# Graph layer with a mixture of experts: the zero fill of token slots in eight pieces among the node tiles, and two products at other places in TensorE's order

## What was changed

The fill of `msrt` leaves ScalarE's queue and becomes eight pieces on SyncE's queue, one behind the load of each of the node tiles 5 to 12. In TensorE's list for an iteration, the gate products of tile n-7 move ahead of n1, and the second half of the sums of tile n moves from the fourth quarter to the third, ahead of n2.

```diff
--- before.py
+++ after.py
@@ -46,6 +46,7 @@
 ROW_AT = [NB * sum(CAPS[:p]) for p in range(PARTS + 1)]
 ROWS = ROW_AT[-1]
 PIECES = 4
+PIECES_M = 8
 LATE = 12
 SUMS = [(p, t) for t in range(NT) for p in (0, 1)] + [(2, t) for t in range(NT)]
 DUE_AT = dict(zip(range(LATE, CHUNKS + 1), (0, 6, 12, 18, 24, 30, 36, 43, 50, 54, 58, 62, 66, 70, 75)))
@@ -437,11 +438,18 @@
                 sp.wait_ge(s["sl_ps"], len(SUMS))
                 sp.dma_start(w1_sb[:, :, :], w1.rearrange("(k p) h -> p k h", p=L)).then_inc(s["ld_w1"], 16)
 
+            def clear_tokens(piece):
+                n0, n1 = (2 * (MSLOTS + 1) * n // PIECES_M for n in (piece, piece + 1))
+                sp.dma_start(msrt.rearrange("(p a) r -> p (a r)", p=L).rearrange("p (n c) -> p n c", c=MREC // 2)[:, n0:n1, :],
+                             zeros[:, 0:MREC // 2].unsqueeze(1).broadcast_to([L, n1 - n0, MREC // 2])).then_inc(s["zfill_m"], 16)
+
             def fused():
                 for t in range(NT):
                     load_last(t)
                     if t == RING:
                         load_w1()
+                    if 0 <= t - RING - 2 < PIECES_M:
+                        clear_tokens(t - RING - 2)
 
             def general():
                 def spill_rows(h, t):
@@ -451,6 +459,8 @@
                                  .rearrange("p h c -> p (h c)")).then_inc(s["sp_ld"], 16)
 
                 load_w1()
+                for piece in range(PIECES_M):
+                    clear_tokens(piece)
                 for t in range(STEP):
                     spill_rows(0, t)
                 with sp.Fori(1, NSUB) as h:
@@ -532,7 +542,7 @@
 
             choose(gp, lambda: roots(NT + 2), general)
 
-            gp.wait_ge(s["zfill_m"], 32)
+            gp.wait_ge(s["zfill_m"], 16 * PIECES_M)
             gp.wait_ge(s["tok_rdy"], 1)
             for t in range(NT):
                 gp.indirect_dma_start(out=msrt[:, :], out_offset=bass.IndirectOffsetOnAxis(ap=mpi[:, t:t + 1], axis=0),
@@ -683,10 +693,6 @@
                     picks(2 * c + 3)
                 for n in due(c):
                     copy_sums(n)
-                if c in (13, 16):
-                    n0 = (MSLOTS + 1) * (c - 13) // 3
-                    act.dma_start(msrt.rearrange("(p a) r -> p (a r)", p=L).rearrange("p (n c) -> p n c", c=MREC // 2)[:, n0:n0 + MSLOTS + 1, :],
-                                  zeros[:, 0:MREC // 2].unsqueeze(1).broadcast_to([L, MSLOTS + 1, MREC // 2])).then_inc(s["zfill_m"], 16)
             act.wait_ge(s["ld_w"], 16 * 15)
 
             def squares(t, par):
@@ -1039,9 +1045,9 @@
 
             def fused():
                 stages((((0, sums(0), 0), (2, up, 0)),
-                        ((3, n1, 0), (7, gate, 0), (6, lift(0), 0), (4, turn_h, 0)),
-                        ((4, n2, 0), (7, logits, 0)),
-                        ((0, sums(1), 0), (6, lift(1), 0), (5, turn_x, 0))))
+                        ((7, gate, 0), (3, n1, 0), (6, lift(0), 0), (4, turn_h, 0)),
+                        ((0, sums(1), 0), (4, n2, 0), (7, logits, 0)),
+                        ((6, lift(1), 0), (5, turn_x, 0))))
 
 
             def spill_sums(c, q):
```

## The computation

```python
x = x + gnn(_layernorm(x), ...)          # below
x = x + ffn(_layernorm(x), ...)

def gnn(x, rbf_r, factor_r, sph_v0, sph_v1, ..., j, i):
    _x = x @ W_down + b_down                                  # 256 -> 64
    l0_pair = _x[j] * rbf_r * factor_r                        # per edge
    agg0 = segment_sum(l0_pair, i)                            # 1 plane
    agg1 = segment_sum(l0_pair[:, None, :] * sph_v1, i)       # 3 planes
    aggh = segment_sum(l0_pair[:, None, :] * sph_v0, i)       # 5 planes
    l0_node = _x * agg0 @ W_up0 + b_up0
    l1_node = sum(square(_x[:, None, :] * agg1 @ W_up1), axis=1)
    lh_node = sum(square(_x[:, None, :] * aggh @ W_uph), axis=1)
    node = concatenate([l0_node, l1_node, lh_node])
    h = silu(_layernorm(node @ W_n1 + b_n1, ln_g, ln_b))
    return h @ W_n2 + b_n2 + x

def ffn(xf, W1, b1, Wg, bg, Wd, bd):
    H = gelu(xf @ W1 + b1)                                    # 256 -> 1024
    probs = softmax(H @ Wg + bg); assign = argmax(probs)
    return probs[assign] * (H @ Wd[assign] + bd[assign])      # per token
```

## The kernel as it stood

| | |
|---|---|
| median of 3 runs (lowest, highest) | 1231.85 us (1226.98, 1234.87) |
| the profiled execution's own time, its span | 1228.04 us, 1226.0 us |
| busy share of the span | PE 69%, PEld 57%, DVE 58%, ACT 34%, POOL 40% |
| edge chunks; node tiles; experts (about) | 40 to 622 us; 625 to 947 us; 990 to 1226 us |
| window 322:362 (first fill): DVE busy, DMA share | 22.10 us of 40.00, 0.86 |
| window 362:400 (between the fills): DVE busy, DMA share | 33.72 us of 38.00, 0.52 |
| window 400:440 (second fill): DVE busy, DMA share | 23.15 us of 40.00, 0.86 |
| window 740:780 (node tiles): PE, DVE, ACT busy, DMA share | 36.52, 27.99, 26.37 us of 40.00, 0.10 |
| the two fills of `sorted_tokens`, issued at 322.1 and 400.6 us | 4240.5 KB each, 32.2 us from issue to landing |
| chain between 290 and 465 us: other waits for slot loads | 4.67 and 3.72 us |
| window 700:900, PE's waits: L977 (n1) for ACT L696 | 9.5 us in 18 waits |
| window 700:900, PE's waits: L997 (n2) for ACT L709 | 8.0 us in 17 waits |
| timeline at 300 us: POOL's scatters, one after the other | 0.98 us each, 0.30 us between |
| the node tile of Rows 3: gelus of the second half of h (ACT L721); first squares (ACT L695) | 792.25 to 793.39 us; 794.42 us |
| the same tile: VectorE's add of the first sums (L1471) | 794.59 to 795.04 us |

### One profiled run, no edit

One profiled execution on the slowest core, in us unless ns is written; L12 is line 12 of the kernel. 1 busy time (PEld: TensorE's weight loads), 2 busy tenths in 40 slices (PEclk: granted clock), 3 DMA queues, 4 the chain that ended last, 5 costly groups with the idle time before them and its releaser, 6 DMA issues.

```text
span 1226.0 us, 21780 instructions
## 1 busy us (share of the span) xinstructions
PE 849.4 (69%) x7430; PEld 700.4 (57%) x7431; DVE 711.9 (58%) x1827; ACT 420.8 (34%) x981; POOL 494.5 (40%) x538
## 2 busy tenths in 40 slices
PE   2565742436747478766647899999987039999996
PEld 2454432325536366555525677777776039999895
DVE  6878687576758577888756776776652201111111
ACT  2232421212312222313002566666665014444331
POOL 0567777777757746577720111011010521111111
PEclk9855765555757655666656999999999569999999
DMA  9787485674865944443231110110071331112110
GB/s 259 203 205 201 105 211 143 138 188 119 176 168 142 221 111 113 123 119 102 80 95 30 31 31 21 31 31 22 11 254 55 129 121 52 46 51 57 49 50 18
DMA packets 113307, 132.23 MB, mean 108 GB/s; under 512 B 44799, under 2 KB 84309, under 8 KB 113079
## 3 DMA queue, kind: packets, MB, share of 16 engines
q1 hardware_dynamic: 73799, 88.54, 27.6%
q0 software_dynamic: 16704, 25.54, 6.7%
q10 hardware_dynamic: 22704, 16.86, 6.2%
HBM read 68.13 MB, written 63.40 MB: 107 GB/s over the span
## 4 chain that ended last, share of the span: by engine, by line
PE 56%; DVE 17%; issue 11%; DMA 6%; POOL 5%; ACT 5%; ACTq 0%; POOLq 0%; SPq 0%; DVEq 0%
PE bank L1004 16%; PE bank L885 10%; PE bank L1103 8%; POOL sorted_edges L511 5%; DMA recs<-sorted_edges 3%; PE bank L977 3%; PE bank L968 3%; DVE arena L1278 3%; PE bank L946 3%; PE bank L842 2%; PE bank L865 2%; DVE work L1289 2%; PE bank L997 2%; DVE work L1294 1%; PE bank L780 1%
## 5 line engine op out<-in xcount | busy, mean ns | idle before, releaser
L511 POOL DMA_INDIRECT sorted_edges<-work x416 | 410.3, 986 | 208.8 <-issue 172.5
L1004 PE MATMUL bank<-work,w_sb 128*128 128x128 f32 x1728 | 212.4, 279 | 4.9 <-ACT work L752 2.9
L1004 PEld LDWEIGHTS bank<-work,w_sb 128*128 128x128 f32 x1728 | 202.7, 193 | 15.8 <-issue 10.9
L885 PE MATMUL bank<-recs,w_sb 80*64 80x144 f32 (+2 forms) x912 | 112.8, 423 | 71.5 <-DVE arena L1348 27.0
L721 ACT ACTIVATE arena<-bank,b1c 128x128 f32<-128x128 f32 x432 | 119.9, 377 | 122.1 <-PE bank L1004 121.8
L885 PEld LDWEIGHTS bank<-recs,w_sb 80*64 80x64 f32 (+2 forms) x912 | 93.2, 208 | 87.5 <-issue 87.5
L524 POOL TENSOR_SCALAR v<-mv 128x2 f32<-128x2 f32 x27 | 10.4, 387 | 277.9 <-DVE mv L1519 235.3
L1721 DVE TENSOR_TENSOR work<-bank,arena 128x256 f32<-128x256 f32 x29 | 12.3, 425 | 170.4 <-PE bank L1103 170.4
L543 POOL DMA_INDIRECT out_x<-work,oix x29 | 28.5, 984 | 197.7 <-DVE work L1723 183.1
L1103 PE MATMUL bank<-arena 128*128 x464 | 104.8, 379 | 0.0
L602 ACT ACTIVATE arena<-bank,from_p 128x1024 bf16<-128x1024 f32 x52 | 57.7, 1110 | 135.4 <-PE bank L815 118.5
(11 more groups left out here) (209 smaller groups left out, 1333.7 us busy)
## 6 DMA issues: line engine op xcount, KB each, us to landing
arena<-in_edge_rows SPq DMA_DIRECT2D x26, 584.0 KB, 5.0
sorted_edges<-work SPq DMA_DIRECT2D x8, 1850.0 KB
sorted_tokens<-work ACTq DMA_DIRECT2D x2, 4240.5 KB, 32.2
arena<-in_L_ffn_Wd SPq DMA_DIRECT2D x8, 1024.0 KB, 12.6
arena<-sorted_tokens SPq DMA_DIRECT2D x29, 257.0 KB, 2.7
arena<-sorted_edges SPq DMA_DIRECT2D x25, 296.0 KB, 2.8
sorted_edges<-work POOLq DMA_INDIRECT x416
w_sb<-sorted_edges SPq DMA_DIRECT2D x19, 296.0 KB
```

The source lines that it names most:

```text
L511: gp.indirect_dma_start(out=srt[:, :], out_offset=bass.IndirectOffsetOnAxis(ap=posi[:, c * CHUNK + t:c * CHUNK + t + 1], axis=0), in_=rec[ ...
L885: done = nc.tensor.matmul(ps[3 + q // 2][h * P:(h + 1) * P, q % 2 * BW:(q % 2 + 1) * BW], sl_ring[n % SL_RING][0:CAPS[part], b, 0:P], sl_o ...
L1004: done = nc.tensor.matmul(out_[:, m * L:(m + 1) * L], w1_sb[:, k, (lo + m) * L:(lo + m + 1) * L], a[:, k, :], start=(k == 0), stop=(k == 1))
```

## Expected

Edge-record scatters on GpSimd, paced by VectorE and TensorE, bound the kernel to about 625 us, then TensorE is 91% busy in node tiles; 1231.85 - 20 - 15 + 1 = 1198 us, 8 times in 10 between 1188 and 1215.

## On the chip

The kernel now needs 4.0% less time.

The changed kernel took 1181.53 us (median of 4 runs, 1179.47 to 1184.01), beside 1230.57 us for the kernel before; the ratio is 0.9601 (0.9564 to 0.9638). That is 49 us less.

| begins at, us | before | after | gained up to here |
|---|---|---|---|
| last scatter of edges | 621.1 | 595.3 | 25.8 |
| first up product of the node tiles | 641.4 | 615.1 | 26.3 |
| last up product | 906.5 | 857.8 | 48.7 |
| last logits product | 948.3 | 902.1 | 46.2 |
| last write of rows | 1217.0 | 1170.7 | 46.3 |

What follows compares the result with a forecast made beforehand.

Steps and rivals of the forecast that it cites:

- 20 us from the fill: Edge chunks: of up to 28 us of slot-load waits at the two fills, 20 us were counted as reaching the end.
- 15 us from the order of TensorE's work: Node tiles: gate products and second sums cover TensorE's waits before n1 and n2; 15 us counted of 17.5 us.
- 1 us lost to the fills in their new place: Node tiles' load queue: eight fills of 1,060 KB, about 8 us each, cost 1 us, as loads are issued early.
- The chain of waits: Edge chunks: slot loads wait 18.57 and 17.77 us, otherwise 3.7 to 4.7; up to 28 us leave TensorE's and VectorE's chain.
- the two longest waits of GpSimd: Edge chunks: GpSimd, with its backlog of scatters, loses 7.2 us after the first fill and 14.7 us after the second.
- its backlog of scatters: GpSimd in the edge chunks: queued scatters, 0.98 us each with 0.30 us between, keep part of the 28 us from the end.
- wait until about the fill's end: Edge chunks: the load of slots waits 18.57 and 17.77 us, until about the end of each fill of about 32 us.
- 17.5 us in all: Node tiles: the 18 and 17 waits, 0.53 us before n1 and 0.47 us before n2, sum to 17.5 us.
- 2.5 off: Node tiles: 15 us counted of 17.5 us, as each eviction starts a little later and the last tiles hang on ScalarE.
- The strongest case for a slower kernel: Node tiles: loads stand behind the fills, eight tiles each wait out a piece, 64 us less 35 saved: 1261 us; slower: 0.04.

## Looking back

### Why the prediction named the causes and came out too high

The forecast was 1198 us in a range of 1188 to 1215 us, from three terms: 20 us from the fill, 15 us from the order of TensorE's work, 1 us lost to the fills in their new place. Measured: 1181.5 us, 49 us less than before. The gain has the two causes that were named, and both were taken too small: two zero fills of 4.24 MB beside the slot loads had cost the edge chunks 26 us, and two waits for ScalarE in every node tile had cost 22 us.

**The fill, 20 us forecast, 26 us measured.** The chain of waits showed 28 us that could go, and the forecast cut this to the two longest waits of GpSimd, 7.2 and 14.7 us, counted as 20, on the ground that its backlog of scatters takes up the rest. That was the step that failed, and the 28 us of the chain were nearer. GpSimd scatters at 1.28 us each without a pause; after the change its waits between 300 and 640 us sum to 78.8 us, of which about 63 are the 0.30 us between two scatters, so it has little time in which to make up a loss. With half of the fill put back into one chunk, as one piece, VectorE waited 16.1 us for a slot load and GpSimd lost 8.1 us at once, near the 7.2 us that the forecast counted for such a fill; but the last scatter came 14.8 us later than after the change, and the kernel took 18 us longer, 3.2 us of it in the node tiles. Before, GpSimd's waits sum to 106.2 us, 27.4 us more than after; the two longest left out a fifth of it. The size is known to some 5 us only: in the five traces without a large fill in the chunks the last scatter begins at 595.0 to 602.3 us, in the two with both fills there at 621.1 and 625.5 us.

**How the fill did harm.** The forecast had the slot loads wait until about the fill's end. The DMA view of the kernel before, from 322 to 352 us, while the first fill is under way, shows another thing (queue q10 is ScalarE's with the fill, q1 is SyncE's with the loads; packets, MB, share of the 16 engines; then KB each, us to landing):

```profile
q10 hardware_dynamic: 4240, 4.34, 70.4%
q1 hardware_dynamic: 1808, 1.62, 22.3%
...
arena<-in_edge_rows SPq DMA_DIRECT2D x1, 584.0 KB, 13.9
...
arena<-pair_table_parts SPq DMA_DIRECT2D x2, 48.0 KB, 11.2
```

and the same stretch after:

```profile
arena<-in_edge_rows SPq DMA_DIRECT2D x2, 584.0 KB, 4.6
...
arena<-pair_table_parts SPq DMA_DIRECT2D x4, 48.0 KB, 1.9
```

Both queues move at once, and each load takes three to six times as long: 13.9 us instead of 4.6 for the edge rows, 11.2 instead of 1.9 for the windows of the table. The slot load stands behind these in SyncE's queue and landed 18.57 us after its issue, at 348.1 us, six us before the fill's end. The Trainium skill, "DMA: Bandwidth & Descriptors", section "Queues, rings and completion order", says that an engine takes turns between the queues that have work, packet by packet. The trace agrees in that both queues move in the same 30 us, with 22.3% of the engines for the loads beside 70.4% for the fill; the single turns are not seen in it.

**Cut or moved: either one frees the chunks.** With the fill cut in eight but left in the chunks the kernel took 0.9596 of the time before, and with both, as in the change, 0.9601. In the former VectorE waits 4.2 us at the longest for a slot load; a piece lands in 7.9 us, and slots are loaded ahead into a ring of four buffers. With the fill moved in two pieces and not cut, the last scatter came at 595.0 us, as in the change, and the kernel took 0.9659: 7 us more than the change, none of it in the chunks. So the 26 us were not the price of the bytes, nor of the place alone. That the large transfer slowed the loads beside it for longer than they are issued ahead of their use is the reading that fits all of these; how far ahead is far enough was tried at one size of piece only.

**The order, 15 us forecast; 22.4 us gained in the tiles and 2.5 us lost behind them.** The mechanism was right: the gate's products and the second sums now run where TensorE had waited 0.53 us for ScalarE's squares and 0.47 us for the turned h, and both waits are gone from the middle tiles. The step that failed is that the waits were counted at their length, 17.5 us in all. A middle tile went from 11.45 to 10.15 us, 1.30 us for waits of 1.00 us. With the gate put back behind n1, a tile took 10.81 us, so its place is worth 0.66 us and that of the sums 0.64 us. From the start of up to the next product it is now 1.51 us instead of 2.00, from turn_h to the next 0.31 instead of 0.85, and the rest, 0.27 us, is in products which start closer behind each other (n1 1.40 instead of 1.47 us, the first lift 1.79 instead of 1.89, and smaller ones). Why they do is not shown.

From the 17.5 us the forecast took 2.5 off, for evictions that start later and for the last tiles, which hang on ScalarE. In the middle tiles the squares start no later (1.52 us after up, before and after), but the drain did cost 2.5 us. That the size fits is luck: about 0.9 us of it is n1's new place behind a gate that waits for the gelus, and about 1.7 us, by the times of the same products in a middle tile, is the clock. In the five traces with the gate ahead of n1 the granted clock falls to 0.50 for some three us, right behind TensorE's wait of 2.18 us for those gelus, and the last n1 takes 2.78 to 2.93 us; in the three with n1 ahead of the gate the clock stays at 1.00 and the last n1 takes 1.56 us. With the order alone changed the kernel was 0.9837 of the time before, with the fill alone 0.9769; the product, 0.9610, is that of the change.

**The new place, 1 us forecast, none measured.** With the fill alone moved, the node tiles took 263.9 us instead of 265.1. The strongest case for a slower kernel, that each tile's load waits out the piece ahead of it, did not come about: a piece lands in 7.5 us and a tile's load is issued over a tile before its use. Even uncut pieces, 26.1 us each, made VectorE wait for a load by 2.8 us once and 0.4 us once.

**Open:** how much of the gain of the cut pieces in the chunks is due to their size and how much to their distance from each other. The end of the chunks differs by 7 us between kernels that have no fill there (595.0 to 602.3 us), so smaller effects there can't be told apart by these runs. What lets the clock fall in the drain is open too: behind a second wait of 2.18 us for gelus, 12 us later in the same trace, it stays at 1.00.

### What to carry to other kernels

A large fill that nobody waits for can still be costly: compare the time that its transfer takes with how far ahead the loads in other queues are issued, and try it in pieces that are shorter than that. A stall in front of an engine with a backlog is put off, not forgiven, when that engine has hardly any idle time to make it up; sum its waits over the whole stage and don't count the longest alone. Where an engine waits a little in each tile for an eviction, look in the same list for work of another tile that is ready at that moment; count somewhat more than the wait for it, and look at the last tiles, where the order that helps in the middle can stand in the way and where a longer wait of TensorE can be followed by a slower clock.

### What the runs showed of the hardware

The same kernel is granted different clocks: the kernel before took 1226.5 us at a mean clock of 0.791 and 1242.6 us at 0.765, on one chip. At the start of the experts, where TensorE has stood nearly idle for the routing (before, busy for 1.84 us from 950 to 990 us, at a clock of 0.50), the granted clock over 40 us was 0.86 to 0.87 in five of the profiled executions and 0.79 in three, and the time from the last logits to the last write was 268.4 to 270.5 us in the former and 271.5 to 273.5 us in the latter. The Trainium skill, "TensorE: Matmul & The Clock Gate", in its part on the clock gate, says that the clock stands at half by default until activity releases it, and that the moment varies from run to run. The two groups fit that, and no run here shows what sets the moment. In the drain of the node tiles the clock fell from 1.00 to 0.50 for some three us in all five traces with the gate products ahead of n1, and in none of the three others.

A large transfer on one queue slowed the loads of another: beside a fill of 4.24 MB on ScalarE's queue, loads of 584 KB on SyncE's landed in 13.9 us instead of 4.6, and loads of 48 KB in 11.2 instead of 1.9.

Differences of 4 us between single executions of such a kernel should not be read as an effect.
